# Sums of a graph network's messages as four column tiles of TensorE

## The edit

The selector's four blocks of 32 columns (one for each edge attribute component) become four products with 32 output rows each, and each streams only the product columns that its component needs: 160, 192, 224 and 192 in place of 416. The product columns are laid out anew, a unit's sums are 224 columns wide, the turn is one transpose of 128 columns and five products with 32 columns of the identity, and the accumulators are six sets of 128 rows, to which two additions of full height go. x stays in its place for the output's products (its own first term, and the first set of the accumulators), instead of being copied into accumulators by four DMAs in the last pass.

```diff
+KIND_STEP = 5 * V_CH
+AT_ES = 3 * V_CH
+MOVED = [(0, (0, 1, 5 * V_CH), V_CH),
+         (5 * V_CH, (3 * V_CH, 3, 2 * V_CH), 0),
+         (6 * V_CH, (0, 1, 7 * V_CH), 0),
+         (6 * V_CH, (0, 1, 6 * V_CH), 0)]
+SUMS = 7 * V_CH
+TAIL = 4 * V_CH
...
-TERMS = [(0, P), (OUT_S, P + V_CH), (OUT_S, P + V_CH), (0, P), (2 * V_CH, P), (2 * V_CH, P), (0, P)]
+TERMS = [(0, O_S + 2 * V_CH), (O_S, 3 * V_CH), (0, OUT_V[1]), (0, OUT_V[2]), (0, O_ALL), (O_S, 3 * V_CH), (0, O_ALL)]
...
-    sums_1 = sb("sums_1", [P, NN])
-    sums_v = sb("sums_v", [P, 6 * NN])
+    xa = sb("xa", [P, NN])
+    acc_k = sb("acc_k", [P, COMP * NN])
+    acc_c = sb("acc_c", [P, 2 * NN])
+    xb = acc_k[:, 0:NN]
...
-                sp.dma_start(sums_1[S_CH:P, :], xa_d[0:S_CH, :]).then_inc(s_xsum, 16)
-                for i, v_i in enumerate((xa_d[S_CH:S_CH + V_CH, :], xa_d[S_CH + V_CH:P, :], xb_d)):
-                    sp.dma_start(sums_v[3 * V_CH:P, 2 * i * NN:(2 * i + 1) * NN], v_i).then_inc(s_xsum, 16)
...
-                    nc.scalar.activation(sums_sb[:, u, :], sums_ps[u][:, 0:PROD], ACT.Copy)\
+                    nc.scalar.activation(sums_sb[:, u, :], sums_ps[u][:, 0:SUMS], ACT.Copy)\
...
-                def add(tensor, r0, src0, rows, set0, set_step, n_sets, off, stride):
-                    ps = bass.AP(bank, src0 * 512 + off, [[512, rows], [stride, n_sets], [1, WINDOW]])
-                    acc = tensor[r0:r0 + rows, :].rearrange("p (s n) -> p s n", n=NN)\
-                        [:, set0:set0 + set_step * (n_sets - 1) + 1:set_step, bass.ds(base, WINDOW)]
+                def add(tensor, sets, col):
+                    ps = bass.AP(bank, col, [[512, P], [WINDOW, sets], [1, WINDOW]])
+                    acc = tensor[:, :].rearrange("p (s n) -> p s n", n=NN)[:, :, bass.ds(base, WINDOW)]
                     return nc.vector.tensor_tensor(acc, ps, acc, ALU.add)
-                k0 = WINDOW
-                add(sums_1, 0, 0, S_CH, 0, 1, 1, 0, P)
-                add(sums_v, 0, S_CH, S_CH, 1, 2, 3, k0 + 2 * WINDOW, -WINDOW)
-                add(sums_v, 0, 0, V_CH, 0, 2, 3, P, P)
-                add(sums_v, V_CH, V_CH, V_CH, 0, 2, 3, P + k0, P + WINDOW)
-                add(sums_v, 2 * V_CH, 2 * V_CH, V_CH, 0, 1, 4, P + k0 + 2 * WINDOW, 2 * WINDOW)
-                add(sums_v, 2 * V_CH, 2 * V_CH, V_CH, 4, 1, 2, P + k0 + WINDOW, 2 * P).then_inc(s_added, 1)
+                add(acc_k, COMP, 0)
+                add(acc_c, 2, TAIL).then_inc(s_added, 1)
...
-                    last = nc.tensor.matmul(sums_ps[ab][:, 0:PROD], selector[:, j * P:(j + 1) * P],
-                                            products[:, g, k, :], start=(t == 0), stop=(t == TILES - 1))
+                    for c, (first, (step, count, length), to) in enumerate(MOVED):
+                        moving = bass.AP(arena, products_at + (2 * g + k) * PROD + first,
+                                         [[ARENA, P], [step, count], [1, length]] if count > 1
+                                         else [[ARENA, P], [1, length]])
+                        last = nc.tensor.matmul(
+                            sums_ps[ab][c * WINDOW:(c + 1) * WINDOW, to:to + count * length],
+                            selector[:, j * P + c * WINDOW:j * P + (c + 1) * WINDOW], moving,
+                            start=(t == 0), stop=(t == TILES - 1))
...
-                nc.tensor.transpose(to[:, 0:P], sums_sb[:, u, 0:2 * S_CH], ident[:, :])
-                for i in range(3):
-                    c0 = 2 * S_CH + i * 3 * V_CH
-                    last = nc.tensor.transpose(to[0:3 * V_CH, (i + 1) * P:(i + 2) * P],
-                                               sums_sb[:, u, c0:c0 + 3 * V_CH], ident[:, :])
+                nc.tensor.transpose(to[:, 0:P], sums_sb[:, u, 0:TAIL], ident[:, :])
+                rest = sums_sb[:, u, TAIL:]
+                for k, at_set, r0, c0, n in ((1, 0, 0, 0, 2), (3, 0, S_CH, 0, 2), (0, 1, S_CH, 0, 2),
+                                             (2, 1, 0, 0, 1), (2, 1, V_CH, 2, 1)):
+                    set_at = TAIL + at_set * WINDOW
+                    last = nc.tensor.matmul(to[r0:r0 + n * V_CH, set_at:set_at + WINDOW],
+                                            rest[:, c0 * V_CH:(c0 + n) * V_CH],
+                                            ident[:, k * WINDOW:(k + 1) * WINDOW], start=True, stop=True)
...
-                sums = [sums_1[:, n0:n0 + P]]
-                for c in range(3):
-                    sums.append(sums_v[:, 2 * c * NN + n0:2 * c * NN + n0 + P])
-                for k in range(3):
-                    m0 = (5 - 2 * k) * NN + n0
-                    sums.append(sums_v[0:3 * V_CH, m0:m0 + P])
+                sums = [xa[:, n0:n0 + P]]
+                for acc, sets in ((acc_k, COMP), (acc_c, 2)):
+                    sums += [acc[:, c * NN + n0:c * NN + n0 + P] for c in range(sets)]
```

More of the change, by code:

```diff
@@ L69 @@
 C_OUT = C_W2 + W_COLS
-OUT_S = V_CH
-OUT_V = (P, P + V_CH, 0)
-TERMS = [(0, P), (OUT_S, P + V_CH), (OUT_S, P + V_CH), (0, P), (2 * V_CH, P), (2 * V_CH, P), (0, P)]
+OUT_S = 0
+OUT_V = tuple(O_S + i * V_CH for i in range(3))
+TERMS = [(0, O_S + 2 * V_CH), (O_S, 3 * V_CH), (0, OUT_V[1]), (0, OUT_V[2]), (0, O_ALL), (O_S, 3 * V_CH), (0, O_ALL)]
 TERM_AT = [C_OUT + sum(n for _, n in TERMS[:t]) for t in range(len(TERMS))]
 W_PACK = C_OUT + sum(n for _, n in TERMS)
-CROSS = [(0, 2, -1, 1), (1, 0, -1, 2), (1, 2, 1, 0), (2, 0, 1, 1), (0, 1, 1, 2), (2, 1, -1, 0)]
 def build(nc, xa_d, xb_d, x_d, src_d, dst_tiles_d, dst_units_d, attr_d, edges_d, node_d, weights_d, out_d, n_nodes, n_edges):
@@ L125, in build @@
     passes_i = sb("passes_i", [P, pairs + 1], I32)
-    ARENA = 2 * NN + node_tiles * FEAT
+    ARENA = 2 * SUMS + SLOTS * WINDOW + SLOTS * FEAT + NG * 2 * PROD
     arena = sb("arena", [P, ARENA])
-    xa = arena[:, 0:NN]
-    xb = arena[:, NN:2 * NN]
-    h_all = arena[:, 2 * NN:].rearrange("p (i c) -> p i c", c=FEAT)
+    h_all = arena[:, ARENA - node_tiles * FEAT:].rearrange("p (i c) -> p i c", c=FEAT)
     at = [0]
@@ L138, in cut @@
         return arena[:, at[0] - n:at[0]]
-    sums_sb = cut(2 * PROD).rearrange("p (u c) -> p u c", u=2)
+    sums_sb = cut(2 * SUMS).rearrange("p (u c) -> p u c", u=2)
     onehot = cut(SLOTS * WINDOW)
@@ L143, in build @@
     gathered = cut(SLOTS * FEAT).rearrange("p (j c) -> p j c", c=FEAT)
+    products_at = at[0]
     products = cut(NG * 2 * PROD).rearrange("p (g t c) -> p g t c", g=NG, t=2)
@@ L213, in build @@
     s_zeroed = sem("accumulators_zeroed")
-    s_xsum = sem("x_placed_in_accumulators")
+    s_sums_zero = sem("unit_sums_zeroed")
+    s_zero_low = sem("last_64_rows_of_x_b_zeroed")
     s_xr = [sem("first_x_rows_loaded"), sem("last_x_rows_loaded")]
@@ L263, in load_x @@
                 sp.dma_start(xa[:, a:b], xa_d[:, a:b]).then_inc(s_x[k], 16)
-                sp.dma_start(xb[3 * V_CH:P, a:b], xb_d[:, a:b]).then_inc(s_x[k], 16)
+                sp.dma_start(xb[0:V_CH, a:b], xb_d[:, a:b]).then_inc(s_x[k], 16)
             load_weights(0)
@@ L334, in _ @@
             pool.memset(ones[:, :], 1.0).then_inc(s_ones, 1)
-            pool.memset(xb[0:3 * V_CH, :], 0.0).then_inc(s_xb_zero, 1)
+            pool.wait_ge(s_ones, 1)
+            pool.memset(xb[2 * V_CH:P, :], 0.0).then_inc(s_zero_low, 1)
+            pool.wait_ge(s_zero_low, 1)
             pool.memset(eps[:, :], 1e-5).then_inc(s_const, 1)
@@ L342, in _ @@
                       allow_small_or_imprecise_dtypes=True).then_inc(s_const, 1)
-            pool.memset(sums_v[0:3 * V_CH, :], 0.0).then_inc(s_zeroed, 1)
+            pool.memset(acc_k[:, NN:], 0.0).then_inc(s_zeroed, 1)
+            pool.memset(acc_c[:, :], 0.0).then_inc(s_zeroed, 1)
             pool.wait_ge(s_ctl, 1)
@@ L454, in _ @@
             dve.sem_inc(s_added, 2)
+            nc.vector.memset(xb[V_CH:2 * V_CH, :], 0.0).then_inc(s_xb_zero, 1)
             dve.wait_ge(s_weights[0], 16)
@@ L457, in _ @@
             scale((S_CH, P), C_PA, P, 1 / math.sqrt(V_CH))
-            scale((3 * V_CH, P), C_PB, P, 1 / math.sqrt(V_CH)).then_inc(s_lin1, 1)
+            scale((0, V_CH), C_PB, P, 1 / math.sqrt(V_CH)).then_inc(s_lin1, 1)
             dve.wait_ge(s_dstu, 16)
@@ L500, in _ @@
             width = lambda a, b: sum(n for _, n in TERMS[a:b])
[L501 to L507, removed]
-            c3 = c / math.sqrt(128.0) / math.sqrt(2.0)
-            for i in range(3):
-                scale(rows, TERM_AT[1 + i], width(1 + i, 2 + i), CROSS[2 * i][2] * c3)
-            for k in range(3):
[L512 to L516, removed]
+            low, mid, high = (0, V_CH), (V_CH, 2 * V_CH), (2 * V_CH, P)
+            scale((0, S_CH), TERM_AT[0], width(0, 1), 1 / math.sqrt(S_CH))
+            scale((S_CH, P), TERM_AT[0], width(0, 1), 1 / math.sqrt(V_CH))
+            scale(low, TERM_AT[1], width(1, 2), 1 / math.sqrt(V_CH))
+            scale(mid, TERM_AT[1], width(1, 2), c / math.sqrt(128.0))
+            scale(high, TERM_AT[1], width(1, 5), c / math.sqrt(128.0))
```

(53 more changed lines are left out.)

## The computation

```python
h_s = s @ lin1_ws * a * _inv(S_IN)
h_v = jnp.einsum('nci,cd->ndi', v, lin1_wv) * a[:, :, None] * _inv(V_IN)
w = silu(edge_scalars @ fc_w1 * _inv(R)) @ fc_w2 * _inv(FC_HID)
w1, w2, w3, w4, w5 = jnp.split(w, [64, 128, 160, 192], axis=-1)
es, ev = h_s[edge_src], h_v[edge_src]
e0, e1 = edge_attr[:, :1], edge_attr[:, 1:4]
m_s1 = w1 * es * e0
m_s2 = w4 * jnp.einsum('eci,ei->ec', ev, e1) * _inv(3)
m_v1 = (w2 * es)[:, :, None] * e1[:, None, :]
m_v2 = w3[:, :, None] * ev * e0[:, :, None]
m_v3 = w5[:, :, None] * jnp.cross(ev, e1[:, None, :]) * _inv(2)
agg_s = segment_sum(concat([m_s1, m_s2]), edge_dst) * inv_nn
agg_v = segment_sum(concat([m_v1, m_v2, m_v3]), edge_dst) * inv_nn
# lin2 of both, plus sc_ws / sc_wv of x; silu and sigmoid gates
x = _layernorm(x + out)
```

## Baseline

| what | value |
|---|---|
| median of 3 runs | 1131.07 us (1130.45 to 1136.98) |
| profiled execution, its own time | 1133.19 us |
| its span in the profile | 1131.4 us |
| TensorE matmul busy | 1052.9 us (93%) |
| TensorE weight load busy | 575.0 us (51%) |
| VectorE busy | 843.5 us (75%) |
| GpSimd busy | 809.2 us (72%) |
| ScalarE busy | 153.1 us (14%) |
| gathers (line 363) | 812, mean 951 ns |
| records of the sums (line 754) | 1624, mean 526 ns |
| granted TensorE clock, mean | 0.979 |

### Profiler output for the unedited kernel

How to read it: one execution, slowest core, us unless ns; L and a number is a source line. 1 busy time by engine, 2 the same in 40 slices (tenths; PEclk the granted TensorE clock), 3 DMA queues, 4 the chain that set the end, 5 groups by cost and what they waited for, 6 DMA issues and landing times.

```text
span 1131.4 us, 21893 instructions
## 1 busy us (share of the span) xinstructions
PE 1052.9 (93%) x4432; PEld 575.0 (51%) x4432; DVE 843.5 (75%) x2469; ACT 153.1 (14%) x296; POOL 809.2 (72%) x843
## 2 busy tenths in 40 slices
PE   6899999999999999999999999999999999999694
PEld 6454554444544545445454454544545445444394
DVE  4687777777877778787787777877777778777375
ACT  3211111110111101111111111011111101111022
POOL 6677777777777777777777777777777777777123
PEclk8899999999999999999999999999999999999797
DMA  6433333333333333334333343333433434334502
GB/s 180 109 99 100 82 101 85 98 100 83 101 86 97 99 84 99 97 86 102 83 100 101 82 101 83 100 99 84 99 85 98 101 82 101 88 95 120 128 2 71
DMA packets 109214, 107.25 MB, mean 95 GB/s; under 512 B 57334, under 2 KB 87584, under 8 KB 109044
## 3 DMA queue, kind: packets, MB, share of 16 engines
q0 software_dynamic: 38880, 66.14, 24.2%
q1 hardware_dynamic: 66932, 38.93, 13.0%
q10 hardware_dynamic: 3392, 2.06, 0.6%
HBM read 103.01 MB, written 4.05 MB: 95 GB/s over the span
## 4 chain that ended last, share of the span: by engine, by line
issue 34%; POOL 34%; DMA 16%; DVE 6%; PE 5%; POOLq 3%; DVEq 2%; SPq 0%; ACT 0%
POOL arena L363 33%; DMA arena<-h_table,index 13%; PE bank L819 3%; DVE arena L546 3%; DMA index<-src_dram 2%; POOLq L230 1%; PE bank L754 1%; DMA dst_units<-dst_units_dram 1%; DVE selector L576 1%; DVE arena L537 1%; POOL arena L250 1%; DVE sums_v L591 1%; POOLq L356 1%; DVEq L591 1%; POOLq L371 0%
## 5 line engine op out<-in xcount | busy, mean ns | idle before, releaser
L363 POOL DMA_INDIRECT arena<-h_table,index x812 | 772.1, 951 | 260.3 <-issue 234.3
L754 PE MATMUL bank<-arena,selector 128*128 128x416 f32 x1624 | 636.2, 526 | 48.5 <-DVE arena L546 48.5
L754 PEld LDWEIGHTS bank<-arena,selector 128*128 128x128 f32 x1624 | 290.6, 190 | 301.1 <-issue 166.1
L546 DVE TENSOR_TENSOR arena<-bank,arena 128x288 f32<-128x288 f32 x812 | 334.7, 448 | 0.0
L537 DVE TENSOR_TENSOR arena<-bank,arena 128x256 f32<-128x256 f32 x464 | 181.2, 391 | 161.3 <-DMA arena<-h_table,index 153.0
L738 PE MATMUL bank<-weights,hidden 64*128 64x224 f32 x1632 | 218.4, 380 | 0.0
L738 PEld LDWEIGHTS bank<-weights,hidden 64*128 64x128 f32 x1632 | 137.5, 187 | 149.5 <-issue 110.8
L401 ACT ACTIVATE hidden<-bank 128x512 f32<-128x512 f32 x118 | 64.2, 544 | 621.3 <-PE bank L728 621.3
L591 DVE TENSOR_TENSOR sums_v<-bank,sums_v 64x96 f32 x590 | 139.7, 252 | 6.4
L576 DVE TENSOR_TENSOR selector<-arena,attr 128x1024 f32<-128x1024 f32 x116 | 126.2, 1088 | 19.8 <-PE bank L754 17.8
L728 PE MATMUL bank<-edges,weights 128*128 128x512 f32 x236 | 116.8, 577 | 2.0 <-ACT hidden L401 2.0
(11 more groups left out here) (57 smaller groups left out, 192.5 us busy)
## 6 DMA issues: line engine op xcount, KB each, us to landing
edges<-edges_dram SPq DMA_DIRECT2D x59, 256.0 KB, 2.8
arena<-h_table,index POOLq DMA_INDIRECT x812, 2.6
edges<-edges_dram SPq DMA_DIRECT2D x59, 192.0 KB
index<-src_dram SPq DMA_DIRECT2D x174, 2.0 KB, 1.6
attr<-attr_dram SPq DMA_DIRECT2D x59, 28.0 KB
arena<-x_dram SPq DMA_DIRECT2D x1, 1120.0 KB, 5.7
index<-src_dram SPq DMA_DIRECT2D x58, 1.0 KB
h_table<-arena ACTq DMA_DIRECT2D x1, 880.0 KB, 5.1
```

Source lines behind the costliest of these rows:

```text
L363: pool.indirect_dma_start(out=gathered[0:rows, j, :], out_offset=None, in_=table, in_offset=bass.IndirectOffsetOnAxis(ap=index[g // 2][0:r ...
L546: last = nc.vector.tensor_tensor(products[:, g, k, 2 * S_CH:].rearrange("p (i a c) -> p i a c", i=3, a=3), kinds, ev, ALU.mult)
L754: last = nc.tensor.matmul(sums_ps[ab][:, 0:PROD], selector[:, j * P:(j + 1) * P], products[:, g, k, :], start=(t == 0), stop=(t == TILES - 1))
```

## Timing with the edit

The edit saved 0.79% of the run time.

The changed kernel takes 1123.87 us (median of 6 runs, 1122.58 to 1124.90) against 1132.07 us of the kernel before in the same comparison. The ratio is 0.9921 with a 95% interval of 0.9903 to 0.9940: faster by 0.8%.

What follows compares the result with a forecast made beforehand. GpSimd's gather issue was taken to bound the loop, 58 passes staying at 17.5 us. With minus 1.8 us for additions and plus 2.7 us for output products, 1131 + 1 was rounded to 1132 us, range 1126 to 1162.

Steps and rivals of the forecast that it cites:

- the change leaves the gathers alone: In the loop: GpSimd's gathers, 0.94 to 0.95 us issued every 1.25 us, stay unchanged, so a pass keeps its 17.5 us.
- the additions (minus 1.8 us): At the end of the kernel: two rounds of additions shrink from 1.4 to about 0.5 us, minus 1.8 us.
- the wider output products (plus 2.7 us): At the end: output products grow from 960 to 1024 columns, 0.11 us on each of 25 tiles, plus 2.7 us.
- a gain of over 1%: Whole kernel: faster by over 1%, chance 0.06, beside 0.64 for within 1% and 0.30 for slower by over 1%.
- GpSimd sets the pace of the loop: In the loop: 14 gathers fill 17.5 us of a 17.56 us pass; TensorE needs at most about 17.5 us.
- side by side: TensorE's sums in the loop: all four new products take the time of 224 columns, 0.39 us, saving 4.6 us a pass.
- only two at a time: TensorE's sums: some 0.67 us a tile; with added array shape changes, the strongest way to slower, about 18 us a pass, 1160 us.
- half a microsecond: TensorE's saving in a pass if products overlap two at a time; longer turns were said to take it back.
- eight records of 224 columns in 1.03 us: Overlap the 64-row halves already show, against 0.19 us each by the sums' rate; basis for two at a time.

## Looking back

### Why the prediction was wrong

The prediction was 1132 us with a range of 1126 to 1162, about no change; the kernel takes 1123.87 us, a ratio of 0.9921 to the kernel before.

**The main cause of the gain** is that x is no longer loaded into the accumulators behind the last pass. Those loads, 2.0 MB by the trace's sizes (800, 400, 400 and 400 KB), kept the DMA engines 99% busy for 12 us, and a gather issued in that time took up to 10.6 us to land (the median of the gathers is 2.6 us), so that VectorE stood 7.73 us and TensorE 6.83 us, which then summed at about half its speed. Now VectorE waits at most 1.25 us for a gather there, and from the last gather to the first output product it is 6.4 us where it was 19.4 us. With the loads put back into the changed kernel the time is that of before (ratio 1.0004, 0.9989 to 1.0020). With nothing but the loads spread over 25 passes of the old kernel, its ratio is 0.9943 (0.9921 to 0.9965), about 6.5 us less.

**The step that failed** is the sentence that the change leaves the gathers alone. It was true of their issue, 1.25 us apart on GpSimd before and after, and not of their landing at the end of the loop. The prediction gives no term to the four loads of x that go away. The last part of its sum had only the additions (minus 1.8 us) and the wider output products (plus 2.7 us), while the part from the last gather to the end fell by 11.7 us. The trace of before had a sign of it: a wait of VectorE for a gather of 7.73 us and a DMA share of 0.99 in the last pass, against 0.38 in the passes.

That the range was missed by only 2 us is in part luck, since the prediction left out two things of opposite sign, these loads and a longer start. With the start mended, as told below, the changed kernel took 1118.96 us, a ratio of 0.9872; to a gain of over 1% the prediction gave a chance of 0.06.

Trainium skill, "DMA: Bandwidth & Descriptors", section "Issuing engines are not separate DMA queues", says that DMAs started by different engines run on the same 16 DMA engines and interleave. The trace agrees: loads from SyncE's queue slowed gathers from GpSimd's queue.

**What held.** GpSimd sets the pace of the loop: with TensorE busy for 16.86 us of a pass before, 14.56 us after, and 16.05 us when the products of 8 of the 14 tiles were done twice, the pass stayed 17.5 us. The prediction asked whether the four narrow products of a tile run side by side, in the time of the widest, or only two at a time. They do run side by side: six tiles in 2.40 us are 0.40 us each, where 0.39 us was said for the width of 224 columns and 0.67 us for two at a time. That was right and worth nothing directly, since TensorE was not the limit. Trainium skill, "TensorEngine Tiling (Array Packing)", section "Key Properties", says that tiles of the array run loads and products in parallel; the 0.40 us agree for four column tiles of f32.

Two small figures of the prediction do not come out of its own numbers: 0.72 us a tile less 0.67 us makes 0.7 us of a pass and not half a microsecond, and eight records of 224 columns in 1.03 us, against 0.19 us each, are about one and a half at a time and not two. Nothing hung on either, since four ran side by side.

**What was mis-sized.** The prediction has no term for the start, so it took it as unchanged; it became 4.6 us longer. The changed kernel has VectorE zero 32 rows first (2.73 us), so its scalings of the projection weights start at 4.42 us instead of 2.96 us, and the second of them falls behind the start of GpSimd's zeroing (4.68 us) and waits for its end at 18.13 us. With that zeroing held back until the scalings were done, they took 0.73 us instead of 14.02 and the kernel 1118.96 us, a ratio of 0.9872 instead of 0.9921: the difference, 0.0049 of 1134 us, says that about 5.6 us were lost there (2 to 9 us by the two intervals together). Trainium skill, "SBUF — State Buffer", section "SBUF: two separate sides", says that VectorE and GpSimd share a pair of ports that one of them locks for a whole instruction; the traces agree with it in that the scaling was held while GpSimd zeroed and was not when the zeroing came later. That it was held through two zeroings, past the end of the first, is more than that sentence says.

Of the wider output products, 0.11 us per tile was expected, 2.7 us in all; the products of successive tiles start 1.86 us apart (1063.27 and 1065.13) where they started 1.66 us apart, 0.20 us more. From the first output product to the end it is still only 1.3 us more, 61.2 us after 59.9 us, because the kernel before ran its first two tiles at a granted clock of 0.50 (twelve records in 2.98 us) and the kernel after runs them at 1.00. The low clock there goes with the loads too: with them spread over 25 passes, the old kernel's first tiles ran at 1.00 (twelve records in 1.60 us) and this part took 57.0 us. Against that the wider products cost 4.2 us.

**What stays open.** With the loads put back the rest of the change nets to nothing, and the profiled executions show of what. Against the kernel before, that kernel's start is 3.3 us longer and its output 2.9 us longer; the stretch from the first to the last gather is 1.2 us shorter, and the one from the last gather to the first output product 5.0 us shorter (14.4 us against 19.4 us). So the shorter work behind the last gathers does pay, some 5 us. Which of the sums, copies, turns and additions it comes from was not separated.

In the changed kernel the stretch from the first to the last gather is 3.7 us shorter (1014.66 us against 1018.34 us). All of it lies in the gather instructions, busy for 768.4 us against 772.1 us with 247.1 us idle between them in both. Why they are shorter is not shown. The changed kernel with the later zeroing had 769.3 us of them, with the loads put back 770.8 us and with the doubled products 772.8 us, so a part of the 3.7 us may be no more than the spread between executions.

### What to carry to other kernels

When one engine's issue sets the pace, a faster engine beside it moves little; look instead at the two ends of the loop, where in this case most of the difference lay. A bulk load placed behind the last pass shares the DMA engines with the last small transfers that the end depends on, so spread it or avoid it. A small VectorE instruction that slips behind the start of a long GpSimd fill can wait for all of it, so order the fill after the work that starts the kernel.

### What the runs showed of the hardware

A scaling of VectorE, 64 x 128 numbers, that started just behind GpSimd's first zeroing waited through both of them: 13.5 us for one instruction, though GpSimd went from one instruction to the next in between, at 12.7 us. The view of that line in the kernel after shows it (shortest, median and longest duration in ns):

```profile
L464 DVE TENSOR_SCALAR weights<-weights x16: 191/238/13514, 4.4 to 33.0; 32x96 f32<-32x96 f32 x6, 64x128 f32<-64x128 f32 x2, 64x160 f32<-64x160 f32 x2, 32x192 f32<-32x192 f32 x2
```

Not every instruction of VectorE was held. In the kernel before, GpSimd zeroed from 4.49 to 20.58 us. A reduction of VectorE that began at 14.00 us took 1.09 us in the midst of it, as the same reduction took 1.07 us after the change, behind the end of the zeroing; a scaling of 116 x 116 numbers that began at 16.69 us took 3.97 us and ended just behind the zeroing. The first three lines are of the kernel before, the last of the kernel after:

```profile
4.49 16.09 POOL L343 MEMSET sums_v<- 96x19200 f32 x1
14.00 1.09 DVE L462 TENSOR_REDUCE lo<-dst_units 116x1 f32<-116x896 int32 x1 [9.80 <-DMA dst_units<-dst_units_dram]
16.69 3.97 DVE L470 TENSOR_SCALAR diag<-ident,lo 116x116 f32<-116x116 f32 x1
18.37 1.07 DVE L478 TENSOR_REDUCE lo<-dst_units 116x1 f32<-116x896 int32 x1
```

TensorE with less to do ran at a lower clock here. In the stretch of the kernel after that is shown below (busy times, then the granted clock, 0.53) it had waited 1.43 us and then 0.42 us, and the two 512-column records took 1.98 us against 1.03 us in a pass of the kernel before, about the 1.2 GHz level in place of 2.4 GHz; the mean clock of the span fell from 0.979 to 0.934.

```profile
501.57:505.20 3.63, 3.63 (x10) 1.59 (x10) 2.86 (x8) 0.60 (x1) 2.82 (x3) 0.53 0.34 84
```

When the products of 8 of the 14 tiles were done twice, the clock was 1.00 in the pass, where it was 0.90 in the pass of the kernel after. So a part of what the shorter sums save was given back by the clock; the pass stayed 17.50 us all the same, since GpSimd set its pace.
